# Attention layer and feed-forward layer on eight cores: P x V placed among the projection matmuls, one transpose for two heads

## What was changed

Three things change. First, in odd steps of attention the P x V of a pair stands behind seven of the step's filler matmuls instead of ahead of all of them (behind five matmuls of the partial product with wo in the last steps), and the probabilities of two heads are transposed by one DMA of 2,304 columns, issued after the odd unit, instead of by one DMA of 1,152 columns for each unit; the exponential that reuses a probability buffer waits for that one DMA. The transposed layout becomes 18 blocks of 128 columns, and P x V reads the blocks i and i+9 together. Second, the rotation tables of the halo tokens are loaded behind the first weight chunk of quad 1 instead of behind the fourth, and the rotation waits for the own tokens' tables only where it uses them. Third, in the first output block of the feed-forward product a token tile is closed three tiles later instead of one.

```diff
--- before.py
+++ after.py
@@ -45,6 +45,8 @@
 NST = 48
 LEAD = 32
 AVLAG = 5
+AVMID = 7
+CLOSELAG = 3
 
 
 def slice_of(i):
@@ -186,7 +188,7 @@
 
         def ptv(p):
             a = PT0 + (p % 3) * PTN
-            return R[:, a:a + PTN].rearrange("p (i q) -> p i q", q=256)
+            return R[:, a:a + PTN].rearrange("p (i q) -> p i q", q=128)
 
         def zt(t, off=0, n=D):
             return XB[:, t * D + off:t * D + off + n]
@@ -206,7 +208,7 @@
             return E(nc.semaphore(name))
 
         s_q0 = [sem(f"quad0_in{c}") for c in range(16)]
-        s_cst, s_cstf = sem("const_cast_in"), sem("const_f32_in")
+        s_cst, s_csto, s_cstf = sem("halo_tables_in"), sem("own_tables_in"), sem("const_f32_in")
         s_w = [[sem(f"w_in{b}_{c}") for c in range(4)] for b in range(2)]
         s_xo = [sem(f"xown_in{c}") for c in range(4)]
         s_sl = [sem(f"slice_in{c}") for c in range(4)]
@@ -217,7 +219,7 @@
         s_vt = (sem("v_transposed0"), sem("v_transposed1"))
         s_sc, s_m0, s_m1, s_m2 = sem("scores"), sem("edge_masked"), sem("halo_masked"), sem("row_min")
         s_exp, s_rcp, s_pn = sem("exped"), sem("sum_rcp"), sem("p_scaled")
-        s_pt = [[sem(f"p_transposed{c}_{hh}") for hh in range(2)] for c in range(3)]
+        s_pt = [sem(f"p_pair_transposed{c}") for c in range(3)]
         s_av, s_dcp = sem("av_done"), sem("av_copied")
         s_sp, s_spd = sem("wo_partial"), sem("wo_spilled")
         s_wj, s_wa, s_wev, s_wst = sem("wo_done"), sem("wo_partial_added"), sem("wo_added"), sem("wo_stats")
@@ -309,15 +311,14 @@
                     lv = last_job("v", g)
                     t.wait_ge(s_vt[0], 16 * VT_AT[0][lv])
                     t.wait_ge(s_vt[1], 16 * VT_AT[1][lv])
-                t.wait_ge(s_pt[p % 3][0], 16 * (p // 3 + 1))
-                t.wait_ge(s_pt[p % 3][1], 16 * (p // 3 + 1))
+                t.wait_ge(s_pt[p % 3], 16 * (p // 3 + 1))
                 t.wait_ge(s_exp, min(2 * p + AVLAG, NU - 1))
                 if p > 125:
                     t.wait_ge(s_dcp, p)
                 pt = ptv(p)
                 for i in range(9):
                     tile = sg + 1 + i if i < 7 else (sg if i == 7 else sg + 8)
-                    mm = t.matmul(bank(2, 256, 128), vtile(g, tile), pt[:, i, :],
+                    mm = t.matmul(bank(2, 256, 128), vtile(g, tile), pt[:, i:i + 10:9, :],
                                   start=(i == 0), stop=(i == 8))
                 mm.then_inc(s_av, 1)
 
@@ -328,10 +329,18 @@
                 scores(u)
                 lo, hi = FILL_AT[u], FILL_AT[u + 1]
                 if u % 2 == 1 and u >= AVLAG:
+                    mid = min(hi, lo + AVMID)
+                    filler(lo, mid)
+                    if u >= 240:
+                        wo_partial((u - 240) * 7, (u - 240) * 7 + 5)
                     av((u - AVLAG) // 2)
-                filler(lo, hi)
-                if u >= 240:
-                    wo_partial((u - 240) * 7, (u - 240) * 7 + 7)
+                    filler(mid, hi)
+                    if u >= 240:
+                        wo_partial((u - 240) * 7 + 5, (u - 240) * 7 + 7)
+                else:
+                    filler(lo, hi)
+                    if u >= 240:
+                        wo_partial((u - 240) * 7, (u - 240) * 7 + 7)
 
             def wo_mm(ob, tt, bk, k0, k1):
                 for kc in range(k0, k1):
@@ -410,11 +419,12 @@
                                           start=(kc == 0), stop=(kc == DC - 1))
                     if ob == 0:
                         lm.then_inc(s_lo, 1)
-                        if tt > 0:
-                            ffn_close(0, tt - 1)
+                        if tt >= CLOSELAG:
+                            ffn_close(0, tt - CLOSELAG)
                     else:
                         if ob == 1 and tt == 0:
-                            ffn_close(0, 7)
+                            for t0 in range(8 - CLOSELAG, 8):
+                                ffn_close(0, t0)
                         ffn_close(ob, tt)
 
         def scalar_program(a):
@@ -456,7 +466,7 @@
                 a.wait_ge(s_m2, u + 1)
                 if u >= 4:
                     p = (u - 4) // 2
-                    a.wait_ge(s_pt[p % 3][u % 2], 16 * (p // 3 + 1))
+                    a.wait_ge(s_pt[p % 3], 16 * (p // 3 + 1))
                 if u >= 2:
                     a.wait_ge(s_rcp, u - 1)
                 a.activation(pbuf(u), PS[:, sbuf0(u):sbuf0(u) + KW], AF.Exp,
@@ -493,7 +503,7 @@
             v.wait_ge(s_lv, 2)
             v.memset(um[:, 64:65], 1.0).then_inc(s_lv, 1)
             v.memset(um[:, 192:193], 1.0).then_inc(s_lv, 1)
-            v.wait_ge(s_cst, 48)
+            v.wait_ge(s_cst, 16)
             v.wait_ge(s_cstf, 48)
 
             def rope(n):
@@ -506,6 +516,8 @@
                     co = KV[:, half * 512:half * 512 + 512]
                     si = KV[:, 1024 + half * 512:1024 + half * 512 + 512]
                 dst = ktile(which, own * 1024 + half * 512, 512) if kind == "k" else qrot(which, half * 512, 512)
+                if own:
+                    v.wait_ge(s_csto, 32)
                 v.wait_ge(s_ev, n + 1)
                 v.wait_ge(s_rope, rp - 1) if rp > 1 else None
                 v.tensor_mul(R[:, SCA:SCA + 512], raw(n), co).then_inc(s_rm, 1)
@@ -626,9 +638,9 @@
 
             for tt in range(8):
                 lora(tt)
-                if tt >= 1:
-                    ffn_add(tt - 1)
-            for o in range(7, 64):
+                if tt >= CLOSELAG:
+                    ffn_add(tt - CLOSELAG)
+            for o in range(8 - CLOSELAG, 64):
                 ffn_add(o)
                 if o >= 56:
                     tt = o - 56
@@ -651,12 +663,12 @@
                 g_.dma_start(out=R[:, a:a + SLOT], in_=src[:, c * SLOT:(c + 1) * SLOT],
                              max_dma_last_dim=8192).then_inc(s_w[blk][c], 16)
 
-            for c in range(4):
+            chunk_load(1, 0, wquad[1])
+            g_.dma_start(out=KV[:, 0:2048], in_=cs_h, max_dma_last_dim=8192).then_inc(s_cst, 16)
+            for c in range(1, 4):
                 chunk_load(1, c, wquad[1])
-            for dst, src in ((KV[:, 0:2048], cs_h), (R[:, COSO:COSO + 2048], cs_o),
-                             (c_edge[:, :], edge_l)):
-                g_.dma_start(out=dst, in_=src, max_dma_last_dim=8192).then_inc(
-                    s_cst, 16)
+            g_.dma_start(out=R[:, COSO:COSO + 2048], in_=cs_o, max_dma_last_dim=8192).then_inc(s_csto, 16)
+            g_.dma_start(out=c_edge[:, :], in_=edge_l, max_dma_last_dim=8192).then_inc(s_csto, 16)
 
             def quad_chunk_used(q, c):
                 if c < 3:
@@ -738,12 +750,14 @@
                 for n in jobs_done_in(u):
                     if KINDS[n] == "v":
                         v_transpose(n)
+                if u % 2 == 0:
+                    continue
                 p = u // 2
                 s.wait_ge(s_pn, u + 1)
                 if p >= 3:
                     s.wait_ge(s_av, p - 2)
-                s.dma_start_transpose(out=ptv(p)[:, :, (u % 2) * 128:(u % 2) * 128 + 128],
-                                      in_=pbuf(u)).then_inc(s_pt[p % 3][u % 2], 16)
+                a = P0 + (p % 2) * 2 * KW
+                s.dma_start_transpose(out=ptv(p), in_=R[:, a:a + 2 * KW]).then_inc(s_pt[p % 3], 16)
             for tt in range(8):
                 s.wait_ge(s_z1, tt + 1)
                 s.dma_start_transpose(out=dview[:, :, tt * 128:(tt + 1) * 128],
```

## What the kernel has to compute

```python
# x: (2, 4096, 4096) float32
q, k, v = x @ wq, x @ wk, x @ wv            # heads of 128; q and k rotated (RoPE)
scores = q k^T * 128 ** -0.5                # 4 query heads share a key/value head
allowed = (j <= i) & (j > i - 1024)
attn = softmax(where(allowed, scores, min))
x = layernorm(x + (attn @ v) @ wo)
out = x @ W.T + b
r = argmax(softmax(x @ gate_w.T + gate_b))  # top 1, its weight is 1
x = layernorm(x + out + x @ A[:r].T @ B[:, :r].T)
```

## The kernel as it stood

| what | value |
|---|---|
| time, median of 3 runs | 2383.47 us (2383.41 to 2412.37) |
| profiled execution, its own time | 2388.82 us |
| span of the profiled (slowest) core | 2387.3 us |
| TensorE matmul busy | 2097.9 us (88%) |
| VectorE busy | 993.3 us (42%) |
| ScalarE busy | 587.1 us (25%) |
| mean DMA rate | 113 GB/s |
| TensorE and VectorE busy, 800 to 1000 us | 174.18 and 138.95 us of 200 |
| granted TensorE clock there | 0.99 |

### Profiler output for the unedited kernel

The page is one execution under the profiler, slowest core; times in us unless marked ns, Lnnn a source line. Parts: engine busy times, 40 slices in busy tenths (PEclk is TensorE's granted clock), DMA queues, the critical chain, the costliest instruction groups (busy, mean ns, idle before and its releaser), DMA issues.

```text
span 2387.3 us, 30994 instructions; the slowest of 8 cores (2353.3 to 2387.3 us)
## 1 busy us (share of the span) xinstructions
PE 2097.9 (88%) x10688; PEld 1016.1 (43%) x10688; DVE 993.3 (42%) x2408; ACT 587.1 (25%) x990; POOL 117.7 (5%) x177
## 2 busy tenths in 40 slices
PE   6499888888888888888888768899999979999998
PEld 2144333444444444444444434344444444444443
DVE  0020005666677666767667664221222422111124
ACT  0130014444444544544444432000000000000003
POOL 3000000000000000000000000000000000000000
PEclk9899989999999999999999989899999989999999
DMA  9973955776777867887767675955554923344426
GB/s 152 170 113 60 152 96 91 111 117 111 127 117 118 126 108 124 123 121 116 124 108 126 110 120 93 155 88 96 100 106 85 190 45 72 72 79 80 80 44 282
DMA packets 407449, 269.28 MB, mean 113 GB/s; under 512 B 358272, under 2 KB 366592, under 8 KB 405248
## 3 DMA queue, kind: packets, MB, share of 16 engines
q0 software_dynamic: 49744, 162.11, 39.9%
q1 hardware_dynamic: 357552, 105.20, 25.2%
HBM read 324.24 MB, written 16.78 MB: 143 GB/s over the span
## 4 chain that ended last, share of the span: by engine, by line
PE 63%; DMA 9%; issue 7%; DVE 7%; ACT 5%; another core or an unknown queue 5%; SPq 1%; DVEq 1%; ACTq 0%; POOL 0%; POOLq 0%
PE PS L403 18%; PE PS L338 16%; PE PS L265 12%; PE PS L248 8%; DMA R<-R 6%; PE PS L320 6%; ACT R L462 5%; DVE PS L529 3%; DVE PS L526 2%; DMA KV<-R 2%; SPq L749 1%; DVE PS L534 1%; DMA R<-wo_r 1%; PE PS L299 1%
## 5 line engine op out<-in xcount | busy, mean ns | idle before, releaser
L265 PE MATMUL PS<-XB,R 128*128 128x512 bf16 x2816 | 654.6, 382 | 3.1 <-ACT R L436 3.1
L403 PE MATMUL PS<-R,KV 128*128 128x512 bf16 x2048 | 462.0, 380 | 1.6 <-DVE XB L592 1.6
L338 PE MATMUL PS<-R,KV 128*128 128x512 bf16 x1840 | 400.0, 381 | 11.9 <-DMA R<-wo_r 11.9
L462 ACT ACTIVATE R<-PS,nmax 128x1152 bf16<-128x1152 f32 x256 | 312.1, 1219 | 389.4 <-DVE rcp L542 382.6
L265 PEld LDWEIGHTS PS<-XB,R 128*128 128x128 bf16 x2816 | 272.7, 99 | 287.7 <-issue 12.3
L248 PE MATMUL PS<-XB,R 128*128 128x512 bf16 x1280 | 288.6, 387 | 73.4 <-DMA R<-wquad 29.4
L403 PEld LDWEIGHTS PS<-R,KV 128*128 128x128 bf16 x2048 | 200.8, 98 | 244.3 <-issue 4.4
L320 PE MATMUL PS<-R,KV 128*128 128x256 bf16 x1152 | 152.1, 279 | 169.7 <-ACT R L462 133.6
L338 PEld LDWEIGHTS PS<-R,KV 128*128 128x128 bf16 x1840 | 180.6, 98 | 231.1 <-issue 15.7
L248 PEld LDWEIGHTS PS<-XB,R 128*128 128x128 bf16 x1280 | 125.8, 99 | 235.7 <-issue 94.0
L534 DVE TENSOR_SCALAR_CACHE_REDUCE PS<-PS,nmid 128x256 f32<-128x256 f32 (+6 forms) x224 | 200.0, 893 | 43.5 <-DVE PS L529 43.5
(11 more groups left out here) (72 smaller groups left out, 1238.4 us busy)
## 6 DMA issues: line engine op xcount, KB each, us to landing
R<-wsl POOLq DMA_DIRECT2D x44, 1024.0 KB, 9.6
R<-wo_r POOLq DMA_DIRECT2D x32, 1024.0 KB, 16.5
R<-w_r POOLq DMA_DIRECT2D x32, 1024.0 KB, 14.2
R<-wquad POOLq DMA_DIRECT2D x16, 1024.0 KB, 40.0
y<-R SPq DMA_DIRECT2D x16, 1024.0 KB, 5.3
XB<-xt POOLq DMA_DIRECT2D x16, 512.0 KB, 35.9
XB<-xt POOLq DMA_DIRECT2D x4, 2048.0 KB, 25.2
XB<-xo POOLq DMA_DIRECT2D x8, 1024.0 KB, 25.8
```

The source lines that it names most:

```text
L265: mm = t.matmul(bank(6 + n % 2), slot_w(i, kc), XB[:, kc * 1024 + half * 512:kc * 1024 + half * 512 + 512], start=(kc == 0), stop=(kc == D ...
L338: mm = t.matmul(bank(bk), dview[:, kc, tt * 128:(tt + 1) * 128], wblk(ob % 2, kc, 0, 512), start=(kc == k0), stop=(kc == k1 - 1))
L403: mm = t.matmul(bank(m % 6), zst, wblk(ob % 2, kc, 0, 512), start=(kc == 0), stop=False)
L462: a.activation(pbuf(u), PS[:, sbuf0(u):sbuf0(u) + KW], AF.Exp, bias=nmax[:, u % 2:u % 2 + 1], scale=-1.0, accum_out=sums[:, u % 2:u % 2 + ...
```

## Timing with the edit

The edit saved 3.0% of the run time.

The changed kernel takes 2318.3 us; the ratio to the kernel before is 0.9695, 95% interval [0.9607, 0.9784]. That is 65 us less, where 113 us were forecast. The profiled execution took 2318.38 us, with a span of 2316.9 us on core 6.

What follows compares the result with a forecast made beforehand. TensorE was taken to bound attention, with short waits. Savings of 84 (full pairs), 5 (pairs with few projection matmuls), 10 (tables) and 14 us (closings) sum to 113 us: 2383 - 113 = 2270 us, range 2225 to 2335 us.

Steps and rivals of the forecast that it cites:

- The step that failed: Attention: double transpose lands in 6 to 8 us, needed about 7 us on; 0.75 of 1.08 us per pair counted.
- opposite case: Double transpose takes some 12 us under attention's weight loads, pair stretches to 9.2 us, kernel 2450 us; chance of slower 0.07.
- 170 us of short waits: Attention: P x V waits 133.6 us for the exponential and 36.1 us for transposes over the kernel.
- P x V behind the filler: Attention: seven projection matmuls put 1.6 us of work before P x V, more than its 1.08 us mean wait.
- 5 us for the pairs with few projection matmuls: Attention: pairs with few projection matmuls save 5 us, beside 84 us for 112 full pairs.
- The fear that VectorE's chain of masks, minima, scaling and rotation would then bind: Attention: VectorE, busy about 70%, has a chain nearly as long as the new pair, so some wait returns.
- The tables: Before attention: halo tables leave three weight chunks earlier, taking 10 us off the 25.6 us wait for rotated evictions.
- The closings: Feed-forward: two more token tiles of work hide about 14 us of the 16.3 us wait for small transposes.

## Looking back

### Why the prediction was right in its direction and wrong in its size

- **The main cause.** Moving P x V behind seven projection matmuls took about 122 us off, and transposing two heads by one DMA gave 94 us of it back. With one transpose per head and everything else of the change, the kernel takes 2223.7 us instead of 2318.3 us; with the pair's transpose and P x V ahead of the filler it takes 2437.5 us, against 2345.7 us with one transpose per head. The change is faster, by 65 us, only because the first part is larger than the second and two small parts add 38 us.

- **The step that failed: what the pair's transpose costs.** The prediction found 1.08 us of waiting in each of 112 full pairs of units and took 0.33 us of it off again, 37 us in all, for the double transpose and for VectorE's chain together. The double transpose alone took 94 us, 0.84 us a pair. (The prediction's opposite case, a pair of 9.2 us instead of 7.32 us, would have been 1.9 us a pair.) It let the double transpose land in 6 to 8 us and needed it about 7 us after its issue. The need was near the mark: in one traced pair, 6.2 us. So was the median, 6.4 us between 600 and 1200 us. But a median was the wrong figure. The 44 slice weight loads land in a median of 9.0 us, and the six longest transposes on the chain that ended last, from 700 to 860 us, each started 1 to 6 us behind the issue of such a load, took 8 to 11 us; such ones held the probability buffers, and the exponential waited 223.0 us for transposes in the whole kernel (1.6 us before). With the loads cut to a sixteenth the median is 4.5 us, the exponential's wait 35.6 us, and the pair's transpose costs 11 us instead of 94 us. The Trainium skill, page "DMA: Bandwidth & Descriptors", section "Queues, rings and completion order", says that each DMA engine takes turns, a packet at a time, between the queues that have work for it. The trace agrees in so far as transposes and loads come from two queues (41.5% and 28.6% of the DMA engines' time from 600 to 1200 us), and a transpose takes about twice its 4.5 us beside a load; the single turns are not seen.

- **By which way it costs.** With six probability buffers in place of four the kernel with the pair's transpose takes 2249.8 us, 26 us instead of 94 us above the kernel with one transpose per head: 68 us are the exponential held by a buffer not yet read. In the 26 us that remain, P x V itself waits 64.2 us for transposes, against 43.5 us with one per head. One transpose per head does not escape by landing sooner beside a load: the five longest on its chain from 700 to 860 us took 9.4 to 10.2 us. What it has instead is that its even half leaves one unit earlier and each holds one buffer, not two; what each of these is worth was not measured apart.

- **A term that was missing: the clock.** The prediction counted waits only. After TensorE had stood for 4.60 us, the granted clock was 0.50, the lower of its two levels, for the next 4 us, and nine P x V matmuls took 2.08 us instead of 1.14 us. Between 400 and 1200 us the mean granted clock was 0.97 with the pair's transpose and 1.00 with one per head. The prediction priced 170 us of short waits, at most 2.9 us each for the exponential, at a clock of 0.99; the changed kernel has fewer and longer ones, at a lower clock. The Trainium skill, page "TensorE: Matmul & The Clock Gate", Part 1, says that a clock gate sets the array to 1.2 or to 2.4 GHz by how busy it has been. The granted clocks of 0.50 behind the wait and 1.00 from 6 us after it on agree.

- **P x V behind the filler: worth what was counted.** The prediction's 1.08 us of waiting, over 112 full pairs, and its 5 us for the pairs with few projection matmuls make 126 us; with one transpose per head the move took 122 us off, and P x V's waits for the exponential fell from 134.8 to 15.8 us. The fear that VectorE's chain of masks, minima, scaling and rotation would then bind did not come true: VectorE is busy 78% of the time there and TensorE 96%. (By its row a projection matmul is 230 ns, not 231; the 1.6 us of seven stand.)

- **The tables: 24.5 us instead of 10 us.** The prediction took 10 us off the 25.6 us that the projections waited for evictions held up by the rotation; 22.6 us of it went. VectorE stood 112.9 us in front of its first rotation before the change and 90.7 us after it, 22 us less, and the evictions followed. The stretch from 60 to 120 us shows TensorE busy 48.5 us instead of 26.4 us, at a granted clock of 0.97 instead of 0.81.

- **The closings: right.** 14 us were forecast for closing the token tiles later and 13.6 us came: with two more tiles of work in front, the wait for the small transposes fell from 16.3 to 3.0 us.

- **How near the total came.** The kernel takes 2318.3 us, 48 us above the 2270 us of the forecast and inside its range of 2225 to 2335 us. The pair's transpose was taken 57 us too low and P x V's move 4 us too high, and the tables gave 14.5 us more than was counted; that the tables covered a part of the miss is luck.

### What to carry to other kernels

A DMA that is merged with its neighbour starts when the later half is ready and lands when the larger whole is through; price it by its landing beside the largest load that shares the DMA engines (8 to 11 us here, where the median was 6.4 us), not by a median, and set that against the time until its source buffer is wanted again. The single transposes were late beside that load too; merging added the later start and the hold on two buffers. Where a change has several parts, a part that loses can hide behind one that wins: here the better kernel was the change without its merged transpose. A short wait in front of one dependent operation is removed almost whole by independent work that is longer than it (134.8 us became 15.8 us here), as long as no other engine binds; here VectorE, 78% busy in the shorter period, did not.

### What the runs showed of the hardware that was not expected

At best, the double transpose lands in 4.5 us and the single one in 3.2 us, so it is not twice as long. Beside a 1 MB load the long ones of the double kind took 8 to 11 us and those of the single kind 9.4 to 10.2 us: there, the size of the transpose hardly showed. And long waits cost TensorE more than their length: after one of 4.60 us the granted clock was 0.50 for 4 us and 0.60 for the next 2 us.
